# An RWKV mixer block: LoRA rows stored transposed and split, multiplied in one fp32r pass, and scan diagonals issued head by head in turn

## The edit

- The lora stage makes the 160 LoRA columns transposed (features on partitions, 512 tokens in a row), moves their five groups of 32 between partitions by DMA so that four batch rows lie above each other, writes the rounded high part (DVE) and the rest, the low part (POOL), in the order of the 32-wide rows, and stores both to `loT`. It runs with six ages instead of four, with more buffers, and `straight` writes every turn out instead of a loop.
- The mixer loads high and low part twice, into 128 partitions; Bp's high part lies in the upper half of the weight rows, its low part in the lower half. One fp32r matmul per tile with 128 contraction rows takes the place of the fp32 one. Hs, Hr, Ht and the copies to hs go.
- `diagonal` and levels 32 and 64 issue the two head halves in turn; both banks are waited for ahead, and both are signalled at the end.

The core of the diff:

```diff
+
+
+def straight(total, lags, step):
+    for t in range(total + max(lags)):
+        step(*[Row(t - g, (t - g) // 2, (t - g) % 2) if 0 <= t - g < total else None for g in lags])
+
+
 def lora(nc, ins, dram, keep, NB):
 
...
-        th = sb("th", [P, 2, NC, NS * LR])
-        jobs = ["xT0", "xT1", "h0", "h1"]
+        th = sb("th", [P, 2 * GRP, T])
+        thb = sb("thb", [LR, 2 * GRP, T])
+        turned = sb("turned", [P, 2, NS, T])
+        high = sb("lo_high", [P, 2, T * NS])
+        low = sb("lo_low", [P, 2, T * NS])
+        jobs = ["xT0", "xT1", "hA", "hB"]
...
-        lags = (0, 1, 2, 3)
+        lags = (0, 1, 2, 3, 4, 9)
+        share = ((0, 1), (2,), (3,), (4,))
+
+        def parts(row):
+            g = row.n // GRP
+            return g, g % 2, share[row.n % GRP], sum(len(s) for s in share[:row.n % GRP])
...
-            pipeline(sp, NB, lags, step)
+                    g, gb, at, slot = tail.n // GRP, tail.n // GRP % 2, tail.n % GRP, tail.n % (2 * GRP)
+                    need(sp, th_done, tail)
+                    if g >= 2 and at == 0:
+                        sp.wait_ge(low_done.sem, NS * (g - 1))
+                    for q in range(4):
+                        sp.dma_start(turned[LR * at:LR * at + LR, gb, q, :], th[LR * q:LR * q + LR, slot, :])\
+                          .then_inc(moved[gb].sem, 16)
+                    sp.dma_start(turned[LR * at:LR * at + LR, gb, 4, :], thb[:, slot, :]).then_inc(moved[gb].sem, 16)
+                if grp and grp.n % GRP == GRP - 1:
+                    g = grp.n // GRP
+                    sp.wait_ge(low_done.sem, NS * (g + 1))
+                    rows = dram["loT"].rearrange("h k (n g r) -> n h g k r", g=GRP, r=T * NS)
+                    for h, part in enumerate((high, low)):
+                        for m in range(GRP):
+                            sp.dma_start(rows[g, h, m], part[LR * m:LR * m + LR, g % 2, :]).then_inc(split_out[g % 2].sem, 16)
+
+            straight(NB, lags, step)
...
+                if grp:
+                    g, gb, qs, first = parts(grp)
...
+                    by_token = high[:, gb, :].rearrange("p (t q) -> p t q", q=NS)
+                    for q in qs:
+                        high_part(nc, by_token[:, :, q], turned[:, gb, q, :]).then_inc(high_done.sem, 1)
...
+                    for n, q in enumerate(qs):
+                        pool.wait_ge(high_done.sem, NS * g + first + n + 1)
+                        low_part(nc.gpsimd, low[:, gb, :].rearrange("p (t q) -> p t q", q=NS)[:, :, q], turned[:, gb, q, :],
+                                 high[:, gb, :].rearrange("p (t q) -> p t q", q=NS)[:, :, q]).then_inc(low_done.sem, 1)
...
+                    for job, lo, hi in (("hA", 0, P), ("hB", P, NS * LR)):
+                        pb.wait_free(pe, tail, job)
+                        for c in range(CT):
+                            last = nc.tensor.matmul(pb.tile(job)[0:hi - lo, :], A[:, c, lo:hi], xx[:, tail.odd, c, :],
+                                                    start=(c == 0), stop=(c == CT - 1))
+                        pb.fill(last, job)
...
+                sp.dma_start(raw[k * LR:(k + 1) * LR, :, :], ins["Bp"].rearrange("s k c -> k s c")).then_inc(w_in.sem, 16)
+
+            def load_h(row):
+                if not (isinstance(row.n, int) and row.n == 0):
+                    pj.wait_filled(sp, row, "miu41", back=1)
+                    settle(sp, keep)
+                src = dram["loT"].rearrange("h k (s b r) -> b (h k) s r", s=NS, b=NB)[row.n]
+                for k in range(2):
+                    sp.dma_start(hs[2 * LR * k:2 * LR * (k + 1), :, :], src).then_inc(H_in.sem, 16)
 
             def step(nxt, cur, mid, old):
                 if nxt:
...
                       .then_inc(h_in[nxt.odd].sem, 16)
-                    need(sp, Hr_done, nxt, back=2)
-
-                    flat = dram["lora"].rearrange("b t k -> (b t k)").rearrange("(s b p k) -> b p s k", s=NS, b=NB, p=P)
-                    sp.dma_start(Hs[:, nxt.odd, :, :], flat[nxt.n]).then_inc(H_in[nxt.odd].sem, 16)
                 if mid:
 
                     tl.wait_drained(sp, mid, "WO1", back=2)
...
                       .then_inc(xm_out.sem, 16)
+                if nxt:
+                    load_h(nxt)
+                if old:
                     need(sp, soft, old)
                     settle(sp, keep)
                     sp.dma_start(dram["table"].rearrange("(b c p) d -> b p c d", c=NC, p=P)[old.n][:, :, 0:TW],
...
-                    pj.wait_drained(pe, row, "Ht1")
+                    need(pe, H_in, row)
                 for c in range(CT):
                     pj.wait_free(pe, row, f"miu{s}{c}")
-                    o = pj.tile(f"miu{s}{c}")[:, :]
-                    if s < 4:
-                        last = nc.tensor.matmul(o, BpP[:, s, c * P:(c + 1) * P], hs[:, :], start=True, stop=True)
-                    else:
-                        last = nc.tensor.matmul(o, Bp4[:, c * P:(c + 1) * P], hs4[:, :], start=True, stop=True)
-                    pj.fill(last, f"miu{s}{c}")
+                    pj.fill(nc.tensor.matmul(pj.tile(f"miu{s}{c}")[:, :], BpK[:, s, c * P:(c + 1) * P].bitcast(F32R),
+                                             hs[:, s, :].bitcast(F32R), start=True, stop=True), f"miu{s}{c}")
 
             def project(row, job, w, s, lo, hi):
 
...
-                    rows = slice(HD * o, HD * o + HD)
                     lv.wait_free(pe, row, f"{job}{o}")
-                    settle(pe, keep)
-                    for ch in range(NC):
-                        for c in range(CT):
-                            for q in range(4):
+                settle(pe, keep)
+                last = [None, None]
+                for ch in range(NC):
+                    for c in range(CT):
+                        for q in range(4):
+                            for o in range(2):
+                                rows = slice(HD * o, HD * o + HD)
                                 t0, at = ch * P + 32 * q, (ch * CT + c) * wide
                                 R = RF[rows, row.odd, c, t0:t0 + 32]
                                 if bonus:
                                     R = RF[rows, row.odd:3:2 - row.odd, c, t0:t0 + 32]
-                                last = nc.tensor.matmul(lv.tile(f"{job}{o}")[32 * q:32 * q + 32, at:at + wide],
-                                                        KG[rows, row.odd, c, t0:t0 + 32], R, start=True, stop=True)
-                    lv.fill(last, f"{job}{o}")
+                                last[o] = nc.tensor.matmul(lv.tile(f"{job}{o}")[32 * q:32 * q + 32, at:at + wide],
+                                                           KG[rows, row.odd, c, t0:t0 + 32], R, start=True, stop=True)
+                for o in range(2):
+                    lv.fill(last[o], f"{job}{o}")
 
             def step(nxt, cur, mid, old):
 
...
+            link(high_part(nc, BpK[:, :, :], raw))
+            link(low_part(nc.vector, BpK[2 * LR:P, :, :], raw[2 * LR:P, :, :], BpK[2 * LR:P, :, :]))
```

More of the change, by code:

```diff
@@ L393, in step @@
                     last.then_inc(ba_done.sem, 1)
-            pipeline(pool, NB, lags, step)
+                if st:
+                    need(pool, var_done, st)
+                    need(pool, xn_done, st, back=2)
+                    if st.n == 0:
+                        pool.wait_ge(ready.sem, 1)
+                    nc.gpsimd.tensor_tensor(rstd[:, st.odd, :], var[:, st.odd, :], half[:, :], ALU.pow)\
+                      .then_inc(rstd_done.sem, 1)
+                if grp:
+                    g, gb, qs, first = parts(grp)
+                    for n, q in enumerate(qs):
+                        pool.wait_ge(high_done.sem, NS * g + first + n + 1)
+                        low_part(nc.gpsimd, low[:, gb, :].rearrange("p (t q) -> p t q", q=NS)[:, :, q], turned[:, gb, q, :],
+                                 high[:, gb, :].rearrange("p (t q) -> p t q", q=NS)[:, :, q]).then_inc(low_done.sem, 1)
@@ L430, in _, with step @@
             pe.wait_ge(w_in.sem, 16)
-            def step(nxt, cur, old, tail):
+            def step(nxt, st, cur, old, tail, grp):
                 if tail:
                     need(pe, xx_done, tail)
-                    for j in range(2):
-                        pb.wait_free(pe, tail, f"h{j}")
-                        for q in (2 * j, 2 * j + 1):
-                            for c in range(CT):
-                                last = nc.tensor.matmul(pb.tile(f"h{j}")[:, (q % 2) * NS * LR:(q % 2 + 1) * NS * LR],
-                                                        xx[:, tail.odd, c, q * P:(q + 1) * P], A[:, c, :],
-                                                        start=(c == 0), stop=(c == CT - 1))
-                        pb.fill(last, f"h{j}")
+                    for job, lo, hi in (("hA", 0, P), ("hB", P, NS * LR)):
[4 more added lines that the diff above has]
+                        pb.fill(last, job)
                 if cur:
@@ L550, in mixer @@
```

(23 more changed lines are left out.)

198 lines of the change are left out of this document (97 added, 101 removed).

## What the kernel has to compute

```python
B, T, C = x.shape                                  # 32, 512, 256
x_last = jnp.concatenate([jnp.zeros_like(x[:, :1]), x[:, :-1]], axis=1)
b_a = x_last - x
xx = x + b_a * miu_x
h = jnp.tanh(xx @ A).reshape(5, B * T, 32)         # A: 256 x 160
miu = jnp.einsum('smk,skc->smc', h, Bp).reshape(5, B, T, C) + lam
x5 = x[None] + b_a[None] * miu
w_in, k_in, v_in, r_in, g_in = (x5[0], x5[1], x5[2], x5[3], x5[4])
w = td_miu + jnp.tanh(w_in @ tdA) @ tdB
k = k_in @ Wk.T * jnp.exp(jnp.minimum(w, 0.0))
v = v_in @ Wv.T
r = r_in @ Wr.T
g = jnp.tanh(g_in @ Wg1) @ Wg2
y = wkv6(r, k, v, w, u)                            # recurrence over 512 tokens, 4 heads of 64
```

## Baseline

| what | us |
|---|---|
| median of 3 runs (3552.46 to 3565.39) | 3562.85 |
| the profiled execution: its time | 3549.62 |
| its span, first to last instruction | 3547.8 |
| lora stage, 28 to 262 | 234 |
| mixer with its loop, 315 to 2420 | 2105 |

### One profiled run, no edit

How to read it: one execution, slowest core, us unless ns; L and a number is a source line. 1 busy time by engine, 2 the same in 40 slices (tenths; PEclk the granted TensorE clock), 3 DMA queues, 4 the chain that set the end, 5 groups by cost and what they waited for, 6 DMA issues and landing times. The chain is left out here.

```text
span 3547.8 us, 89495 instructions
## 1 busy us (share of the span) xinstructions
PE 2933.6 (83%) x36676; PEld 2063.0 (58%) x36676; DVE 2231.6 (63%) x4335; ACT 1031.9 (29%) x1891; POOL 1395.2 (39%) x1064
## 2 busy tenths in 40 slices
PE   4657899898899899899898989984116999999998
PEld 3553555554555555555555555553115888888887
DVE  4554575665565565575565565664755777877875
ACT  3651424333323322332332432432001221221221
POOL 2433334333333333433433343331004565566564
PEclk7888999998999998999998998985557999999999
DMA  4652111211211211111121121113044354354353
GB/s 141 202 178 61 62 48 41 76 47 42 76 42 48 76 42 48 61 56 48 53 64 48 41 76 45 44 57 50 0 15 130 85 124 102 85 119 105 86 116 49
DMA packets 237584, 256.17 MB, mean 72 GB/s; under 512 B 47392, under 2 KB 203440, under 8 KB 237136
## 3 DMA queue, kind: packets, MB, share of 16 engines
q1 hardware_dynamic: 208592, 199.68, 19.0%
q0 software_dynamic: 28672, 51.46, 7.4%
HBM read 154.43 MB, written 96.67 MB: 71 GB/s over the span
## 5 line engine op out<-in xcount | busy, mean ns | idle before, releaser
L1135 POOL TENSOR_TENSOR x<-tt,hpm 128x512 f32<-128x512 f32 x320 | 385.7, 1226 | 611.2 <-DVE tt L922 595.4
L678 PE MATMUL lv<-RF,KG 64*32 64x64 f32 (+1 forms) x20480 | 275.8, 209 | 134.0 <-issue 91.3
L678 PEld LDWEIGHTS lv<-RF,KG 64*32 64x32 f32 x20480 | 246.3, 114 | 211.9 <-issue 205.9
L1763 ACT ACTIVATE logits<-xb,b 128x512 f32<-128x512 f32 x256 | 167.5, 686 | 645.4 <-PE xb L1622 506.8
L131 POOL TENSOR_TENSOR w_low<-w,w_high 128x2048 fp32r<-128x2048 f32 x32 | 156.3, 4883 | 476.5 <-DVE w_high L127 476.5
L922 DVE SCALAR_TENSOR_TENSOR tt<-pj,col,bam 128x512 f32<-128x512 f32 x320 | 233.5, 746 | 96.8 <-PE pj L651 45.4
L1639 PE MATMUL xb<-w_high,h_high 128*128 128x256 f32 x1024 | 292.4, 286 | 0.0
L1639 PE MATMUL xb<-w_high,h_low 128*128 128x256 f32 x1024 | 289.9, 283 | 0.0
L1639 PE MATMUL xb<-w_low,h_high 128*128 128x256 f32 x1024 | 289.9, 283 | 0.0
L651 PE MATMUL pj<-hs,BpP 128*128 128x512 f32 x512 | 255.8, 623 | 16.4 <-ACT hs L1209 16.2
L1622 PE MATMUL xb<-x_high,w_high 128*128 128x512 f32 x512 | 211.5, 413 | 40.9 <-DVE x_low L131 32.7
(11 more groups left out here) (236 smaller groups left out, 6168.1 us busy)
## 6 DMA issues: line engine op xcount, KB each, us to landing
scratch_table<-tbl SPq DMA_DIRECT2D x32, 544.0 KB, 4.3
x<-in_x_dram SPq DMA_DIRECT2D x32, 512.0 KB, 3.6
scratch_hT<-hp SPq DMA_DIRECT2D x32, 512.0 KB, 2.8
hpm<-scratch_hT SPq DMA_DIRECT2D x32, 512.0 KB, 5.6
xm_in<-in_x_dram SPq DMA_DIRECT2D x32, 512.0 KB, 6.1
mb<-scratch_mod SPq DMA_DIRECT2D x32, 512.0 KB, 5.4
out_dram<-xm SPq DMA_DIRECT2D x32, 512.0 KB, 4.4
scratch_table<-mb SPq DMA_DIRECT2D x32, 512.0 KB, 5.8
```

What stands on the lines that cost most here:

```text
L678: last = nc.tensor.matmul(lv.tile(f"{job}{o}")[32 * q:32 * q + 32, at:at + wide], KG[rows, row.odd, c, t0:t0 + 32], R, start=True, stop=True)
L1135: nc.gpsimd.tensor_tensor(x5[:, slot, c, :], tt[:, (2 * s + c) % T_RING, :], hp[:, row.odd, c, 1:T + 1], ALU.add).then_inc(x5_done.sem, 1)
L1763: xb.drain(nc.scalar.activation(h_raw[:, f // 2 % 2, f % 2, :], xb.tile(f"H{g}{f}")[:, 0:TB], ACT.Gelu, bias=b1[:, mid.odd, f:f + 1]), f"H ...
```

## A guess before measuring

VectorE was taken to bound each mixer step's first half, TensorE the second. From 3549.6, less 124 (mixer steps) and 4 (mixer ends), plus 5 (lora stage), came 3427; half the distance to the median made it 3433 us, range 3365 to 3515.

## Measured

Faster: a run takes 5.0% less time than it did.

The changed kernel takes 3385.43 us (median of 4 runs, 3381.24 to 3387.61) against 3564.12 us of the kernel before beside it (4 runs): the ratio is 0.9503, 95% interval 0.948 to 0.9527. The prediction was 3433 us, with a range of 3365 to 3515. The measured time lies inside, but two parts of the sum, the lora stage and the mixer, missed by large amounts in opposite directions, and the experiments are about these two.

What follows compares the result with a forecast made beforehand.

Steps and rivals of the forecast that it cites:

- Which half a matmul lies in: Mixer step: VectorE sets the first half, TensorE the second; S_R and S_G blend pairs save 2.8 us, the other three hide.
- Diagonals: Mixer scan levels: two row halves overlap, saving 0.44 us at level 32 and 0.93 at level 64, 1.4 a step.
- the reading of 10.5 ns as a floor: Scan diagonals: one instruction costs 10.5 ns however many tiles overlap, so levels 2 to 16 stay at 1.35 us.
- What VectorE's half gives: First 17.6 us of a mixer step, where VectorE idles 1.4: 1.0 us a step gained, between 0 and 1.4.
- The clock: Mixer: a TensorE clock dip reaching tdB and K costs 2.3 us, at most 3.4; 1.2 a step charged as mean.
- The lora stage: Stage before the mixer: 6.4 us a row, with 6.0 of transfers at 336 GB/s; 12 less, end 17 more, net +5.
- rows over 8 us: Lora stage: rows taking over 8 us were one of the signs that the prediction is wrong.
- The burst: Lora stage: 2.6 MB of transfers after every fourth row, which the next x load stands behind on SP.
- Rival 3: Lora stage: TensorE at half clock becomes the bound, 9.0 us a row, +80 beside +5, 3513 us; chance 0.1.
- The load of the rows: Mixer: SP's load of 1.31 MB a step takes 3.9 us, is wanted 20 us later, and so is hidden.
- rival 1: Mixer: row halves take turns or the clock takes most; 5.2 - 1.4 - 1.7 = 2.1 us a step, 3490; chance 0.2.
- rival 2: Mixer: clock holds and levels halve; 5.2 + 0.7 + 0.6 = 6.5 us a step, 3355; chance 0.12.

## Looking back

### Why the prediction was right, and where it was wrong

*Which half a matmul lies in* held for the short step: the first three blends cost it nothing, the last two 2.7 us, though a pair takes 0.74 us and not 0.49. It failed for the long step, which the sum did not look at by itself: there the first three cost 5.5 us, by the stalls that come with them.

*Diagonals* held. Level 64 fell by 0.75 of the 0.93 predicted and level 32 by 0.35 of 0.44; level 16 fell by no more than 0.06, so the reading of 10.5 ns as a floor held (128 matmuls in 1.29 us are 10.1 ns). The Trainium skill's TensorEngine Tiling (Array Packing), Theoretical Speedup, gives up to twice: level 64 came to 1.65 times, level 16 to 1.05.

*What VectorE's half gives* was mis-sized: 2.8 us in the usual step, not 1.0. The step of the earlier trace rows was one of the quick ones (62.4 us; most of the short ones take 64.3). In that quick step the same stretch takes 21.4 us, 1.1 more than after, as forecast. The usual one has a stall of 1.06 us in level 4 and a dip of the clock around it. The sum had no term for stalls: before they are 3.9 us a step (88.7 in 23 steps), after 2.2.

*The clock* failed, in sign. I charged 1.2 us a step, against the 1.36 that came back: 2.6 us a step, 79 us of the 111 by which the mixer's sum was short. The dip itself costs 3.3 us over K and tdB in such a long step, my upper price (3.4) and not the 2.3. The step that failed is the sentence that priced a dip over tdB and K as something the change would bring. The earlier trace rows showed 0.67 over K in the long step of the kernel before; I used it as a price for the change and did not ask what it cost the kernel as it stood. The Trainium skill's TensorE: Matmul & The Clock Gate, Why this matters for your kernels, holds that idle gaps between bursts bring the clock back to half. The trace agrees: with gaps of 4.16 and 2.32 us the window's clock is 0.73. But the wider gaps come earlier in the step, and what runs slowly behind them is work that VectorE hides.

*The lora stage* failed in size: +69 for +5, and rows over 8 us were my own sign of being wrong. They take 8.40 us over all 31 (hT's stores leave from 41.6 to 302.05), 9.3 in steady groups of four, past the 9.0 that I gave as the worst, though the total stays under that bound's +85. The rows are 62 us of the 64 missed; the end, from the last hT store to the mixer's first transfer, grew by 18.9 us, for the 17 of the sum. The failing step is the 6.0 us of transfers: 336 GB/s was worked out as 188 over 0.56 from a stage without moves between partitions, and full, this one moves about 255. The burst, which I named as something that the next x stands behind and gave no price, is 16 of the 64 us. SP's issuing had no term; taking x off SP gave 8 more by the first transfer, which the time doesn't show. The run with x off SP still stands 40 us over my sum: its rows take 7.20 us over all (8.05 steady, from 151.0 to 263.7 in 14 rows) in place of 6.4, which is 25 us in 31 rows, and its end grew by 34 us in place of 17. Rival 3 had the right place with the wrong mechanism: TensorE is busy 168 us of 304.

*The load of the rows* is hidden in the steady state, as said. Only the first row waits for it, 53.7 us at the mixer's start, and that start grew by 2.5 us.

The total came near by luck: the mixer gave 111 us more and the lora stage took 64 more than the sum had, and these are unlike mistakes of opposite sign. The 1.7 us that rival 1 takes off beside the 1.4, and the 0.6 that rival 2 adds, don't follow from the terms that they name; neither entered the forecast.

### What to carry to other kernels

Before you price what a change may do to the clock or to a stall, read what the kernel pays for it now, and in its usual step as well as in its quickest: a dip that is already there is a gain that a change can bring. A rate worked out as GB/s over DMA share holds for that mix of transfers alone; for many small ones, count the issuing queue's time as well, and look for what a burst on one queue stands ahead of. Matmuls on different row halves overlapped here where the columns were 64 or the column tiles few (levels 1, 32 and 64), and gained almost nothing where instructions already followed each other at 10.5 ns.

### What the runs showed of the hardware

SP takes 0.37 to 0.41 us to issue a load of x or a store of hT in the lora stage before, and 0.4 to 1.7 us in the runs with fuller queues (four moves between partitions in 2.4 to 5.9 us). Three transfers of a third cost more than one: 20 us for 64 more issues, with a DMA share that falls from 0.94 to 0.83. TensorE's long stalls end 1.2 to 2.1 us after a 16384-byte transfer of instructions has landed. And TensorE's matmuls lengthened in one place cost as much as all of them lengthened, 148 us for two pairs and 143 for five, as a long step's stall then lies ahead of tdB and half the clock behind it.
